# Norms of two expert stages moved into the stages ahead, weight splits moved to VectorE, rows stored first, and an own order of the first rounds in a 64-wide attention

### Which function is being tuned?

```python
def _layernorm(x, axis=-1, eps=1e-05):
    m = jnp.mean(x, axis=axis, keepdims=True)
    v = jnp.var(x, axis=axis, keepdims=True)
    return (x - m) / jnp.sqrt(v + eps)

x = x + _L0_xattn_ref(_layernorm(x), ctx, ctx, ...)   # 16 heads of 16
x = x + _L0_ffn_ref(_layernorm(x), ...)               # 16 experts choose 64 of 256 tokens
x = x + _L1_xattn_ref(_layernorm(x), ctx, ctx, ...)   # 16 heads of 64
x = x + _L1_ffn_ref(_layernorm(x), ...)               # 8 experts, each token takes its best 2
x = x + _L2_xattn_ref(_layernorm(x), ctx)             # one head, no projections
x = x + _L2_ffn_ref(_layernorm(x), ...)               # quantised weights, silu
x = x + _L3_xattn_ref(_layernorm(x), ctx, ctx, ...)   # 16 heads of 16
x = x + _L3_ffn_ref(_layernorm(x), ...)               # block-quantised linear
```

```python
# expert choice (layer 0): each expert takes its top 64 tokens of each sequence
logits = silu(h @ router_w1) @ router_w2
weights, idx = top_k(softmax(logits.transpose(0, 2, 1)), cap)
weights = weights / (weights.sum(-1, keepdims=True) + 1e-9)
out = silu(h[idx] @ w1) * (h[idx] @ w2) @ w3 * weights  # added back at idx
# top 2 (layer 1): each token takes 2 of 8 experts, widths 256 x4 and 512 x4
probs = sigmoid(h @ router_w.T); topw, sel = top_k(probs, 2)
topw = topw / (topw.sum(-1, keepdims=True) + 1e-20)
out = sum over the 2 of relu(h @ W1[sel])**2 @ W2[sel] * topw
```

### What does the change do?

There are four parts.

1. The norms of groups 0 to 2 of both expert stages (12 of 16 tiles) are made in the attention ahead, into a buffer `early` at the start of the stage-local memory; only group 3 is left in the expert stage. In the narrow attention this stands at steps 64, 67, 70 (statistics) and one step later (normalising). In the 64-wide attention it stands in the last batch: statistics of group 0 at step 13, normalising at step 15, group 1 around the last low parts, group 2 ahead of the last addition to x. As `early` overlies buffers of the attention, VectorE waits until these are done with. GpSimd makes the powers.
2. Expert choice: the stores of normalised rows are issued first and x behind them, with a count of its own (`x_saved`), for which GpSimd waits after the first two gathers. ScalarE's three first weight copies stand behind the hidden layers of groups 0 to 2 instead of ahead of everything.
3. Top-2 experts: VectorE makes all 12 rests, seven among the scores, four behind the row numbers, the last behind the first rows' low part; TensorE's first tile waits for six pieces and its first down product for all. ScalarE's copies are ordered two a group.
4. 64-wide attention, batch 0: an own order of rounds, k0, hT, v0, q0, v1, k1 ahead of the first scores, then q1 | k2 | q2 | k3, q3 | v2, v3 at steps 0 to 4. The two banks alternate by this order. VectorE makes the low context ahead of normalising, ScalarE zeroes one half of `k_lo` ahead of the first k and the other behind the first hT, and issues the two copies of the first queries' high part itself; SP copies k round 1 ahead of the first scores. GpSimd copies the output weights behind the norm of sequence 1.

```diff
+def early_stats(nc, dve, chip, sem, g):
+    norm_stats(nc, dve, chip.x, sem, chip.early, g * GT, GT, g, g * GT)
+def early_apply(nc, dve, chip, sem, g):
+    norm_apply(nc, dve, chip.x, sem, chip.early, g * GT, GT, g, chip.early.hn[:, g * GT:(g + 1) * GT, :], sem["hn"], g * GT)
+        chip.early_groups = GROUPS - 1
 # head_attention
-    early = ["hT", ("k", 0), ("q", 0)]
-    FIRST_STEP = {("k", 1): 0, ("q", 1): 0, ("v", 0): 1, ("k", 2): 1, ("v", 1): 2, ("q", 2): 2, ("k", 3): 3, ("q", 3): 3, ("v", 2): 4, ("v", 3): 4}
+    early = [("k", 0), "hT", ("v", 0), ("q", 0), ("v", 1), ("k", 1)]
+    FIRST_STEP = {("q", 1): 0, ("k", 2): 1, ("q", 2): 2, ("k", 3): 3, ("q", 3): 3, ("v", 2): 4, ("v", 3): 4}
-            sp.wait_ge(sem["zeros"], 1)
-            for what in "kq":
-                place(0, what, 0)
+            place(0, "k", 0)
+            place(0, "q", 0, parts=("lo",))
+            place(0, "k", 1)
             places(0, True)
...
+                    if not more and s == NU - 3:
+                        for what in "kq":
+                            dve.wait_ge(*placed(B - 1, what, NKQ - 1))
+                        early_stats(nc, dve, chip, e_sem, 0)
+                    if not more and s == NU - 1:
+                        early_apply(nc, dve, chip, e_sem, 0)
...
                 if (s - 1 - LAG) % TB == 0:
                     low_output(B - 1, (s - 1 - LAG) // TB - 1)
+                if s == NU + 1:
+                    early_stats(nc, dve, chip, e_sem, 1)
+            early_apply(nc, dve, chip, e_sem, 1)
+            for g in range(2, chip.early_groups):
+                early_stats(nc, dve, chip, e_sem, g)
+                early_apply(nc, dve, chip, e_sem, g)
             add(B - 1)
...
             norm_rstd(nc, pool, chip, sem, nb, TB, 0)
+            norm_rstd(nc, pool, chip, sem, nb, TB, 1)
             nc.gpsimd.tensor_copy(w.Wo_hi, w.WoT).then_inc(sem["Wo_hi"], 1)
-            norm_rstd(nc, pool, chip, sem, nb, TB, 1)
 # narrow_head_attention
+                if norms_ahead(T, 0) is not None:
+                    g = norms_ahead(T, 0)
+                    if g == 0:
+                        for kind in "qkv":
+                            dve.wait_ge(sem[projected[kind]], B)
+                        dve.wait_ge(sem["ctx_lo"], B)
+                    early_stats(nc, dve, chip, e_sem, g)
+                if norms_ahead(T, 1) is not None:
+                    early_apply(nc, dve, chip, e_sem, norms_ahead(T, 1))
 # expert_choice_ffn
-            sp.dma_start(chip.x_rows.rearrange("(t p) d -> p t d", p=P), chip.x[:, :, :]).then_inc(sem["saved"], 16)
             for g in range(GROUPS):
-                sp.wait_ge(sem["hn"], g + 1)
+                if g >= E_G:
+                    sp.wait_ge(sem["hn"], g - E_G + 1)
...
+            sp.dma_start(chip.x_rows.rearrange("(t p) d -> p t d", p=P), chip.x[:, :, :]).then_inc(sem["x_saved"], 16)
...
+            for g in range(E_G, GROUPS):
+                norm_stats(nc, dve, chip.x, sem, nb, g * GT, GT, g - E_G, g * GT)
+                norm_apply(nc, dve, chip.x, sem, nb, g * GT, GT, g - E_G, hn[:, g * GT:(g + 1) * GT, :], sem["hn"], g * GT)
...
-            for n in range(3):
-                high_weights(0, 0, n)
             keep_hT(0)
             for g in range(1, GROUPS):
                 keep_hT(g)
                 keep_hidden(g - 1)
+                high_weights(0, 0, g - 1)
 # top2_experts, TensorE
             pe.wait_ge(sem["table"], 1)
-            pe.wait_ge(sem["W_lo_pool"], POOL_PIECES)
-            pe.wait_ge(sem["W_lo_dve"], PIECES - POOL_PIECES)
+            pe.wait_ge(sem["W_lo"], W1_PIECES)
...
+                if s == 2:
+                    pe.wait_ge(sem["W_lo"], PIECES)
 # top2_experts, ScalarE
-            for n in range(3):
-                high_weights(n)
             for g in range(GROUPS):
                 keep_hT(g)
-                if g + 1 < GROUPS:
-                    high_weights(3 * g + 3)
+                for n in (2 * g, 2 * g + 1):
+                    high_weights(n)
                 keep_scoreT(g)
```

201 lines of the change are left out of this document (111 added, 90 removed).

### What does the profiler show before the change?

The page is one execution under the profiler, slowest core; times in us unless marked ns, Lnnn a source line. Parts: engine busy times, 40 slices in busy tenths (PEclk is TensorE's granted clock), DMA queues, the critical chain, the costliest instruction groups (busy, mean ns, idle before and its releaser), DMA issues. The chain is left out here.

```text
span 1678.3 us, 29353 instructions
## 1 busy us (share of the span) xinstructions
PE 1422.7 (85%) x9650; PEld 1142.5 (68%) x9650; DVE 1072.9 (64%) x2475; ACT 843.1 (50%) x1960; POOL 493.3 (29%) x432
## 2 busy tenths in 40 slices
PE   4899873999999849999999995699876996888885
PEld 3566542888888747888888872599754985655553
DVE  4677643666666547777787765544377644597776
ACT  2566542444444437776677664255445352555451
POOL 2112011477777620000000004355322302143343
PEclk8899866999999979999999997799979996799887
DMA  4322124456556356554554434122272003221110
GB/s 141 125 89 84 49 101 164 114 133 163 140 128 157 61 147 138 123 119 115 129 131 109 108 115 133 36 78 77 72 236 82 1 0 78 75 76 63 62 46 25
DMA packets 140109, 168.91 MB, mean 101 GB/s; under 512 B 20136, under 2 KB 131880, under 8 KB 137448
## 3 DMA queue, kind: packets, MB, share of 16 engines
q1 hardware_dynamic: 115000, 131.42, 27.2%
q0 software_dynamic: 16032, 27.01, 7.6%
q10 hardware_dynamic: 8976, 9.17, 1.8%
HBM read 75.66 MB, written 24.12 MB: 59 GB/s over the span
## 5 line engine op out<-in xcount | busy, mean ns | idle before, releaser
L1131 ACT ACTIVATE a_probT<-a_t 128x512 f32<-128x512 f32 x256 | 151.8, 602 | 173.3 <-PE a_t L860 145.0
L941 DVE TENSOR_REDUCE a_nmax<-a_s 128x2 f32<-128x512 f32 x256 | 170.8, 685 | 99.9 <-PE a_s L856 99.7
L63 POOL TENSOR_TENSOR a_rstd<-a_veps,minus_half 128x2 f32<-128x2 f32 x32 | 23.2, 726 | 484.1 <-DVE a_veps L57 484.0
L856 PE MATMUL a_s<-a_ka,a_qa 48*128 48x256 f32 x512 | 124.1, 344 | 47.8 <-DVE a_nmax L941 22.2
L856 PEld LDWEIGHTS a_s<-a_ka,a_qa 48*128 48x128 f32 x512 | 79.0, 203 | 108.6 <-issue 59.2
L441 DVE TENSOR_REDUCE a_nmax<-a_score 128x2 f32<-128x512 f32 x128 | 87.8, 686 | 86.2 <-PE a_score L334 86.0
L536 ACT ACTIVATE a_prob<-a_score,a_nmax 128x256 f32<-128x256 f32 x256 | 120.2, 480 | 34.8 <-DVE a_nmax L441 34.7
L1665 POOL DMA_INDIRECT x_rows<-f_hn,scatter_row x60 | 129.5, 2159 | 16.4 <-issue 16.4
L860 PE MATMUL a_t<-a_qa,a_ka 50*128 50x256 f32 x512 | 124.8, 342 | 2.7 <-DMA a_qa<-a_m_lo 1.5
L1608 ACT ACTIVATE f_gate<-f_gate 128x512 f32<-128x512 f32 x64 | 38.3, 599 | 131.9 <-PE f_gate L1411 113.7
L1521 DVE TENSOR_TENSOR f_y<-f_gate,f_value 128x512 f32<-128x512 f32 x64 | 44.0, 687 | 82.4 <-PE f_value L1411 82.4
(11 more groups left out here) (388 smaller groups left out, 4424.2 us busy)
## 6 DMA issues: line engine op xcount, KB each, us to landing
area_odd<-in_L_experts SPq DMA_DIRECT2D x15, 1536.0 KB, 6.8
a_k_hi<-a_k_fresh_hi SPq DMA_DIRECT2D x128, 128.0 KB, 2.4
a_ctxT<-in_ctxT SPq DMA_DIRECT2D x64, 128.0 KB, 2.6
a_ka<-a_k_hi SPq DMA_DIRECT2D x128, 64.0 KB, 2.6
a_k_lo<-a_k_fresh_lo SPq DMA_DIRECT2D x64, 128.0 KB, 2.4
a_q<-a_q_fresh_hi SPq DMA_DIRECT2D x64, 128.0 KB, 2.4
a_q<-a_q_fresh_lo SPq DMA_DIRECT2D x64, 128.0 KB, 2.4
a_qa<-a_q_hi SPq DMA_DIRECT2D x120, 64.0 KB, 2.6
```

The lines of the kernel that those rows point to most:

```text
L856: last_s = nc.tensor.matmul(ps_s[i][:, half, :], qa[rows, u % RING, j, half * P:(half + 1) * P], ka[rows, u % RING, j, :], start=True, sto ...
L941: nc.vector.tensor_reduce(nmax[:, u % 2, :, i * PPU + j], ps_s[i][:, :, :], AX.X, ALU.max, negate=True).then_inc(sem["nmax"], 1)
L1131: nc.scalar.activation(probT[:, t % NPT, i, :, :], ps_t[i][:, :, :], ACT.Exp).then_inc(sem["exp"], 1)
```

### How long did it take before?

| | |
|---|---|
| median of 3 runs | 1681.35 us (1675.80 to 1683.08) |
| profiled execution | 1680.07 us, span 1678.3 us, mean TensorE clock 0.911 of full speed |
| busy, share of the span | PE 1422.7 us (85%), PEld 1142.5 (68%), DVE 1072.9 (64%), ACT 843.1 (50%), POOL 493.3 (29%) |
| narrow attention | to 235.5 us |
| expert choice | 235.5 to 590.3 |
| 64-wide attention | 590.3 to 1010.9 |
| top-2 experts | 1010.9 to about 1213 |
| the remaining three stages | to the end |

### What was expected?

No single engine fills the span; the wait ending last at each of three stage borders counts. Terms -6.4 + 0 - 7.4 + 3.0 - 6.2 = -17.0 against 1680.07 gave 1663 us, range 1656 to 1674.

### Did it help?

Faster: a run takes 1.1% less time than it did.

Seven runs of the changed kernel have a median of 1660.04 us (1650.99 to 1667.85), seven of the kernel before 1679.97 us (1674.26 to 1686.40). The ratio is 0.9887, 95% interval 0.9856 to 0.9918: faster by 14 to 24 us. The forecast was 1663 us and -17.0; the profiled executions are 1680.07 and 1660.04 us, -20.0. The sum was nearly right, but only one of its four terms came out within its bounds.

A forecast was written before the change was run, and what follows sets the result against it.

The forecast's parts named there:

- signs of being right: First transposes right behind border, span near 17.5 us, copies 7 to 8 sooner, last border 7.3, row numbers 46 to 48.
- Cover in the narrow attention: Narrow attention's end: three groups' norms fit VectorE's idle gaps, cost 0 with half a us to spare; bound +2.
- Term 1: Expert choice: with three of four norms made ahead, TensorE's transposes no longer wait; -6.4 us, bounds -5.3 and -8.
- rival 2: Expert choice's first gathers run into the weight load, 1671.5 us; chance 0.23 for three rivals singly, together.
- Term 2: 64-wide attention's start: new order of first rounds frees the second k round's copies sooner; -7.4 us, bounds -4.2 and -8.6.
- Term 3: 64-wide attention's end: norms made there delay the last units and output product; +3.0 us, bounds +1 and +5.5.
- Rival 1: Norms at the 64-wide attention's end cost their whole time, +14, 1674 us; three rivals singly 0.23, this within 0.5% 0.07.
- Term 4: Top-2 experts: TensorE starts 5.2 us sooner, ScalarE's copies save 1.5, VectorE's pieces cost 0.5; -6.2, bounds -4.5 and -7.5.
- Rival 3: 64-wide attention: new round order gains nothing, SP's copies being the bound, 1670.5 us; three rivals singly, together 0.23.
- Rival 4: Whole kernel slower: denser TensorE work lowers the clock grant in long stages; 1696 us at 0.89; chance 0.04.

The follow-up runs named there:

- experiment 6: Changed kernel, with TensorE made to wait at the start of both expert stages until the one norm left is done; 1669.64 us.
- experiment 2: Changed kernel, with GpSimd's copy of the output weights back between the norms of sequences 0 and 1, subtraction uncut; 1662.24 us.
- 10: Changed kernel, with two groups normed ahead behind the last unit and GpSimd's subtraction in eight pieces behind the fourth k round's low part; 1650.27 us.
- 12: The kernel of 10 (late subtraction pieces, two groups normed ahead), timed in five rounds against the kernel before; 1650.76 us, ratio 0.9869 (0.9844 to 0.9895).
- experiment 9: Changed kernel, with ScalarE's weight copies of the top-2 stage in the old order, three ahead of the first transposes' copies; 1676.36 us.
- experiment 4: Kernel before, with 32 identity transposes on TensorE ahead of its first transposes in both expert stages; 1680.71 us, before beside it 1673.99.
- experiment 5: Changed kernel, with the rests of six first weight pieces of the top-2 stage back on GpSimd; 1660.81 us.

### Why the forecast held, and where it did not

The forecast of -17.0 against -20.0 was luck in good part: terms 1, 2 and 4 all fell outside their bounds, in opposite directions. That was the prediction's own sign of being wrong ("fewer than three of four terms within their bounds"). Of its signs of being right only the first transposes at the border came true. The span from there was 15.1 us, not 17.5; the second k round's copies came 5.1 us sooner, not 7 to 8; the last border stood 8.5 us behind the output product, not 7.3; the row numbers came after 42.4 us, not 46 to 48. In the second profile of the changed kernel two of these are near the forecast (7.0 us sooner, border at 7.0). VectorE did wait 1.12 us for GpSimd at the end of the 64-wide attention, the other sign of being wrong, but at no cost: it waited 1.86 us more for TensorE behind it.

**Cover in the narrow attention: right.** The third normalising starts at 225.66 and the next wanted work at 227.58, held by TensorE for 0.54 us: half a microsecond of margin, as said.

**Term 1, forecast -6.4, measured -8.8, beyond its bound of -8: mechanism right, size off.** The wait is 5.3 us, as computed. The clock, named only as the bound, is worth 1.3 (experiment 6). The remaining 2.2 (24.96 less 22.03, less the 0.7 by which the old first norm was longer than the one held for) was priced at 1.2, as the second group's wait: that is 1.4 of it (its transposes some 1.9 us behind the first in experiment 6, 3.23 before), and 0.8 is the first hidden-layer product, 2.09 us instead of 2.89, the clock again. ScalarE's three weight copies were not on the path: before, they ended at 238.6 and ScalarE then waited 3.54 us for TensorE. The gathers came at 266.94 and their rows were transposed 6.8 us later, 6.9 before: rival 2 is out.

**Term 2, forecast -7.4, measured -2.1 (-3.7 in the second profile), outside its bounds: this is the step that failed.** Two errors. The first: "The row says it costs the path nothing." I had priced the copy (1.9 us) beside the normalising and forgotten the subtraction that follows on GpSimd, 4.55 us, which had stood at 613.77 in the kernel before and met a scaling only in its last half us. Moved against VectorE's work, it met the first scaling whole, and VectorE, in order, could not go on to the low part. The scaling takes 4.61 us in the changed kernel and 2.78 in experiment 2, and ends both times 0.4 us behind GpSimd's instruction; beside eight pieces it takes 1.25. The Trainium skill's rule ("SBUF — State Buffer", Who interferes with whom), that of VectorE in a two-port mode and GpSimd the second to start waits for the first one's whole instruction, agrees with these rows. The same section of the Trainium skill says that a VectorE instruction with at most one input in SBUF, outside those modes, does not contend with GpSimd; the trace agrees, the low part beside the same subtraction took 0.86 us. With the subtraction out of the way (10 and 12) the gain is 5.1 and 4.7 us, still short of 7.4. The second error is what is left: k round 1's copies start 15.2 us behind the first product and not 12.8, since TensorE waits 1.4 us for banks that VectorE and ScalarE have not read (0.99 ahead of v0, 0.44 ahead of k1), and since the clock came up at 594.9, not 4.3 us behind that product but 9.2. In the changed kernel's second profile, with the clock up within 3 us, it was 13.3, so most of these 2.4 us vary with the clock.

**Term 3, forecast +3.0, measured +4.3 and +1.7 in two profiles: inside its bounds, one part of it wrong.** (Over the eight profiles with this tail it was +1.7 to +6.7, mean +3.8.) The first statistics delayed unit 14 by 1.7 us, of the 2.1 named. The output product, late by 1.0, was 1.5 longer for the clock and not for the norms beside it: at full grant, in the second profile, it took 6.0 us with the same norms beside it. Rival 1 (+14) is out.

**Term 4, forecast -6.2, measured -10.7, outside its bounds: mechanism right, size off.** I had written of the old time: "partly because ScalarE put up to three weight copies between; with two after the transposes' copies, beside the router product, I take 1.5 us off." *Scores* shrank by 5.4 us here and by 6.7 in the four profiles at full grant, and the order of ScalarE's copies, with the clock that goes with it, accounts for it (experiment 9). How the two share it is not shown: a kept clock alone brought TensorE 3.2 us (experiment 4). The wait is the 5.3 us forecast. The 0.5 that I had VectorE pay was paid: its last rest puts the last copy 0.5 us behind TensorE. Still, with GpSimd's rests put back *scores* is 0.7 longer, not 0.5 shorter (experiment 5).

**The sum came out right since these errors cancel, which is luck:** +5.3 from term 2, -4.5 from term 4, -2.4 from term 1, +1.3 from term 3; the -2.7 left to -20.0 lie in the five stretches priced at nothing, most of it in the first and the last, which vary by 11 us from run to run. Rival 3 named the size of term 2's miss (nothing gained there) but not its cause: SP's copies were not the bound. Rival 4 is out: mean grant 0.915, before 0.911.

### What carries over to other kernels?

A long GpSimd instruction was a wall here for VectorE's scalings, normalisings and two-operand subtractions in SBUF: before moving such an instruction, look what VectorE does in its whole new time, and cut it into pieces or put it where VectorE has slack. Where an in-order engine makes both the parts of a short chain and bulk work, the bulk goes behind each link of the chain: nine copies of 1 us ahead of the transposed groups' copies instead of behind them cost 8.5 us. Work put into this stage's tail cost nothing behind the last unit; ahead of it, it delayed the unit and at times cost the clock too. And a kernel whose same code varies by 11 us at either end can't be priced by one run: read the stretch, and profile it twice.

### What did the hardware show?

- The same instructions in the same order gave tails of 18.1 to 23.1 us, and the longer ones had the lower grant (in the two stretches 1.00 and 1.00 at 18.1 us, 0.79 and 0.78 at 20.7). In the 8 us ahead of the output product TensorE was busy 5.6 us where no norm stood ahead of unit 14, and 4.7 us at full grant where one did.
- Thirty-two useless transposes (3.7 us) held the grant at 1.00 over a wait of 5.3 us, and brought 0.1 us to expert choice: the next wait took it away.
- Eight GpSimd pieces took 5.8 us for 4.55 in one, and VectorE's scaling beside them 1.25 us for 0.6.
